# A decoder layer on eight cores: four of six weight subtractions move from GpSimd to VectorE, ScalarE copies the experts' results, and rows are sent between scalings

## The chip, the cores and the metric

The kernel runs on the eight cores of one Trainium2 chip. Every core computes four of the 32 batch elements (256 tokens of 256 numbers each) with all the weights, and no core waits for another. The metric is the device time in microseconds (us) of the slowest core. A core has five engines with instruction queues of their own: TensorE (PE in the profile; its weight loads are PEld), VectorE (DVE), ScalarE (ACT), GpSimd (POOL) and SyncE (SP, which issues DMAs). Each runs its queue strictly in order; the queues meet only in semaphores.

## What is computed

```python
x = layernorm(x + gated_linear_attention(x))          # first pass
q = x @ w_q; k, v = split(ctx @ w_kv)                 # second pass: 16 heads of 64
out = softmax(q @ k.T * scale) @ v
out = relu(out @ w_out1) @ w_out2
x = layernorm(x + layernorm(out) * gamma)
probs = softmax(x @ gate_w + gate_b)                  # third pass: 8 experts, 2 a token
gates, idx = top_k(probs, 2)
y_e = relu(x @ w1[e] + b1[e]) @ w2[e] + b2[e]
x = layernorm(x + sum over the token's two experts of gate * y_e)
```

## The kernel before

**Products.** TensorE multiplies in a reduced format, so each operand is split in two parts: ScalarE rounds it (the upper part) and VectorE or GpSimd subtracts that from the original (the lower part). `product` (L66 to L70) sums three matmuls of the parts. The weights of the experts are 16 pieces of 128x1024 numbers: pieces 0 to 7 are w1 of the eight experts, 8 to 15 their w2. `round_piece` (L2032) rounds a piece on ScalarE and `rest_piece` (L2037) subtracts, on the engine that it is given. The first matmul of the experts waits until all eight lower parts of w1 stand, and `results(0)` until those of w2 do.

**The second pass** works element by element, 0 to 3, and in each by eight pairs of heads, p = 0 to 7 (PAIRS = 8). For a pair TensorE makes scores, VectorE takes maxima, ScalarE the exponentials, VectorE the reciprocals of their sums (`reciprocals`, L1580), and GpSimd scales the exponentials in four instructions (L1212). Only then may TensorE transpose them (`probabilities_transposed`, L1310, which waits for `normal`) into two banks, named t*p*,0 and t*p*,1, that ScalarE and VectorE copy out, and multiply with the values (`weigh_values`, giving o*p*). In TensorE's queue the transposes of pair 7 stand ahead of a product for the next element's keys, of the value products of pairs 6 and 7, and of all that ends the element: `project_heads` ("h", 48 matmuls), `project_out` ("z", 12), then two normalisations whose variances VectorE hands to GpSimd for a power (L1230) and takes back.

**Routing of the element before** runs inside the next one. In element i, VectorE computes for element i-1 the gates after pairs 2 and 3, the blocks after pair 4 (`route_blocks`), and after pair 5 the places, `route_slots`, which ends with the semaphore `slots_made`. In its queue the reciprocals of pair 7 stand just ahead of `route_slots`, and the copy of t6,1 just behind it. After the scalings of all eight pairs GpSimd copies the rows (`copy_rows`) and sends them to their places in DRAM by four indirect DMAs (`dispatch`: two row tiles, two experts a token), after a wait for `slots_made`.

**The experts** take their tokens in 23 blocks of 128 rows. The first five (EARLY) hold rows of the first three elements only; VectorE lists them in `order_early`, and GpSimd gathers them while the last element ends. The routing of that element stands on the path: normalise, gate (`choice`), blocks, places, send, and then gather further blocks. For each block TensorE transposes the rows, makes the hidden layer and the results; VectorE copied the results out (`read_results`), and GpSimd scatters them. After block 1's scatter in GpSimd's queue come the gathers of blocks 5, 6 and 7.

**Where the subtractions stood before:** GpSimd had piece 0 after the sending in element 3, piece 6 after the five gathers, and 11, 12, 13 and 15 after the last `copy_rows`; VectorE had 1 after o6, 2 to 4 after o7 and `order_early`, 5 and 7 after h, 8 and 9 after the last normalisation, 10 ahead of the blocks, and 14 behind the places.

Of the kernel before, what the change touches and what calls it, by code (L numbers as in the profile page):

```python
# [24 lines left out]
ACT = mybir.ActivationFunctionType  # L25
# [961 lines left out]
def cross_attention_pass(nc, block, sems, shared, weights, router, experts, x, context, gamma, x_out, finish_before, before):  # L987
# [8 lines left out]
    B, T, D = x.shape  # L996
    INNER = weights.wq.hi.shape[2]
    DH = 64
    PAIRS = INNER // P
    KT = D // P  # L1000
    TT = T // P
# [35 lines left out]

    UNROUNDED = ("z", "l", "r")

    POOL_EXPERTS = (range(0, 1), range(6, 7))  # L1040

    def copied_by(unit):

# [26 lines left out]
    with ExitStack() as ctx:  # L1070
# [105 lines left out]
        @block.gpsimd  # L1176
        def _(pool):
            pool.wait_ge(before, 1)
            router.build(pool, shared.filled_all)
            for n in range(weights.needed["v"], len(pieces)):  # L1180
                weights.rest_piece(pool, n)

            def copy_rows(n):


                pool.wait_ge(router.sent, 16 * TOP * TT * n)
                nc.gpsimd.iota(rows[:, :, :, D:D + 1].bitcast(I32), pattern=[[router.TOKENS, TOP], [P, TT], [0, 1]], base=n * T,
                               channel_multiplier=1).then_inc(router.rows_made, 1)
                pool.wait_ge(x2_made, n * TT + TT + 1)
                nc.gpsimd.tensor_copy(rows[:, 1, :, 0:D], rows[:, 0, :, 0:D]).then_inc(router.rows_made, 1)  # L1190

            def dispatch(n):

                pool.wait_ge(router.rows_made, 2 * n + 2)
                pool.wait_ge(shared.filled_all, 16)
                pool.wait_ge(router.slots_made, TOP * (n + 1))
                for tt in range(TT):
                    for k in range(TOP):
                        t = n * TT + tt
                        nc.gpsimd.indirect_dma_start(shared.dispatched, bass.IndirectOffsetOnAxis(router.slot[k][:, t:t + 1], 0), rows[:, k, tt, :],  # L1200
                                                     None, bounds_check=shared.blocks * P - 1, oob_is_err=False).then_inc(router.sent, 16)

            for i in range(B):

                for p in range(PAIRS):
                    for j in range(2):
                        for tt in range(TT):
                            if j == 0 and tt == 0:
                                pool.wait_ge(recip_made, i * PAIRS + p + 2)
                                pool.sem_inc(pool_gate, 1)  # L1210
                            e = E[:, p % 4, j, tt, :]
                            ins = nc.gpsimd.tensor_scalar(e, e, recip[:, p % 4, j, tt:tt + 1], 1.0, ALU.mult, ALU.mult)  # L1212
                    ins.then_inc(normal, 1)
                if i > 0:
                    copy_rows(i - 1)
                    dispatch(i - 1)
                if i == B - 1:
                    for e in POOL_EXPERTS[0]:
                        experts.rest_piece(pool, e)

                    pool.wait_ge(router.sent, 16 * TOP * TT * i)
                    pool.wait_ge(router.ordered, 1)
                    pool.wait_ge(*heads_done)
                    for b in range(router.EARLY):
                        experts.gather(b)
                    for e in POOL_EXPERTS[1]:
                        experts.rest_piece(pool, e)
                for n in range(2):
                    pool.wait_ge(var_made, i * 2 + n + 2)
                    nc.gpsimd.tensor_tensor(rstd[:, n], var[:, n], neg_half[:], ALU.pow).then_inc(rstd_made, 1)  # L1230
            last_element["rows"] = lambda: copy_rows(B - 1)
            last_element["dispatch"] = lambda: dispatch(B - 1)

        @block.tensor
# [233 lines left out]
        def _(act):  # L1468
# [29 lines left out]

            EXPERTS = {f"t{PAIRS - 2},1": range(0, 2), f"o{PAIRS - 1}": range(2, 8), "h": range(8, 16)}

            def round_experts(unit):
                for e in EXPERTS.get(unit, ()):
                    experts.round_piece(act, e)
# [44 lines left out]
        def _(ve):  # L1550
            dve = nc.vector
# [175 lines left out]
                link(dve.tensor_tensor(r.part[:, 1], r.is_low[:], r.prob[:, :, 0:NE], ALU.mult))  # L1727
                link(dve.tensor_reduce(r.weight[:, :, n * TT:(n + 1) * TT], r.part[:], AX.X, ALU.add))

            EXPERTS = {f"o{PAIRS - 2}": (1,), f"o{PAIRS - 1}": (2, 3, 4), "h": (5, 7)}  # L1730

            def mark_blocks(first, count, hits):

# [309 lines left out]
def experts_pass(nc, block, sems, shared, weights, router, last_element, x, out, w_shape):  # L2043
# [7 lines left out]
    BATCH, T, D = x.shape  # L2051
# [5 lines left out]
    TT = TOKENS // P  # L2057
    GROUPS = 4
    GT = TT // GROUPS
    BLOCKS = shared.blocks  # L2060
    PLACES = TOP * TOKENS
    XB = weights.XB
    YB = 6
# [4 lines left out]
    with ExitStack() as ctx:  # L2068
# [17 lines left out]
        y_sb = sb("y_sb", [P, YB, D])  # L2086
# [18 lines left out]
        y_ps = sem("y_ps"); y_made = sem("y_made"); y_stored = [sem(f"y_stored{n}") for n in range(YB)]  # L2105
# [29 lines left out]
        def _(pool):  # L2135
# [14 lines left out]
                weights.gather(b)  # L2150

            last_element["rows"]()
            for e in (11, 12, 13, 15):
                weights.rest_piece(pool, e)

            for b in range(EARLY):
                pool.wait_ge(xb_loaded[b], 16)
            last_element["dispatch"]()
# [111 lines left out]
        def _(act):  # L2270
# [12 lines left out]
            def round_hidden(b):  # L2283
                act.wait_ge(t_ps, b + 1)
                if b >= 2:
                    act.wait_ge(y_ps, b - 1)
                nc.scalar.activation(flat(hT.hi[:, b % 2]), tps[:, b % 2], ACT.Copy).then_inc(hT_hi, 1)  # L2287

            def run(first, last):
                for b in range(first, last + 1):  # L2290
                    late = b + 2 in (EARLY, EARLY + 1)
                    if b + 2 < BLOCKS and not late:
                        round_rows(b + 2)
                    if b + 1 < BLOCKS and b + 1 != EARLY:
                        rectify(b + 1)
                    round_hidden(b)
                    if late:
                        round_rows(b + 2)
                    if b + 1 == EARLY:
                        rectify(EARLY)  # L2300
# [6 lines left out]
            last_element["act_exponentials"]()  # L2307
            round_rows(2)
            rectify(1)
            run(1, BLOCKS - 1)  # L2310


            for g in range(GROUPS):
# [6 lines left out]
        def _(ve):  # L2320
            dve = nc.vector
# [8 lines left out]
                dve.tensor_tensor(flat(hT.lo[:, b % 2]), tps[:, b % 2], flat(hT.hi[:, b % 2]).bitcast(F32),  # L2330
                                  ALU.subtract).then_inc(hT_lo, 1)

            def read_results(b):
                ve.wait_ge(y_ps, b + 1)

                if b >= YB:
                    ve.wait_ge(y_stored[b % YB], 16 * (b // YB))
                dve.tensor_copy(y_sb[:, b % YB], yps[:, b % 2, 0:D]).then_inc(y_made, 1)  # L2338

            def run(first, last, between):  # L2340
                for b in range(first, last + 1):
                    late = b + 2 in (EARLY, EARLY + 1)
                    if b + 2 < BLOCKS and not late:
                        rows_rest(b + 2)
                    if b < BLOCKS:
                        hidden_rest(b)
                    read_results(b - 1)
                    if late:
                        rows_rest(b + 2)
                    for do in between.get(b, ()):  # L2350
                        do()
# [9 lines left out]
            last_element["logits"]()  # L2361
            last_element["choice"]()
            rows_rest(2)
            weights.rest_piece(ve, 10)
            last_element["blocks"]()
            last_element["slots"]()
            weights.rest_piece(ve, 14)

            mark, total = last_element["mark"], last_element["sum"]
            run(1, BLOCKS, {1: [last_element["order_rest"], lambda: mark(1), lambda: total(1)], EARLY: [lambda: mark(2)], EARLY + 1: [lambda: total(2)],  # L2370
# [142 lines left out]
```

## Time and profile before

| | us |
|---|---|
| median of 3 runs | 550.09 (549.89 to 552.89) |
| the profiled execution | 551.61 |
| its span on the slowest core (core 7) | 549.9 |
| spans of the eight cores | 541.5 to 549.9 |
| busy in that span: PE, DVE, ACT, POOL | 416.4, 375.7, 250.2, 215.4 |

The first pass ends near 172 us of the span, elements 0 to 3 of the second pass take from there to about 407 us, and the experts' blocks from there to 524 us; sums and the last normalisation end the kernel. All times below are us from the start of the span, of core 7. A line of the timeline gives start, duration, engine, line of the kernel, operation, tiles and, in brackets, the idle time of the engine ahead of it and what ended it.

### The profile page before, as it was taken

The page shows a single profiled execution, that of the slowest core. Times are in us where ns is not written, and L with a number is a line of the kernel's source. Part 1 is how long each engine was busy: PE and PEld are TensorE (multiplying, and loading weights), DVE is VectorE, ACT ScalarE, POOL GpSimd, SP SyncE. Part 2 cuts the span into 40 slices and gives each one's busy share as a digit, 9 for nine tenths or more (in the row PEclk, how much of TensorE's full clock was granted, in tenths as well). Part 3 has the DMA queues.
Part 4 walks back from the last instruction along what each step waited for, and adds up shares of the span by engine and source line. Part 5 has one row for each costly group of instructions (what it writes and reads, how often), then busy time and mean ns, then how long its engine had stood idle before and what let it go on. Part 6 is the DMA issues. An engine that isn't in the chain of part 4 may idle for free.

```text
span 549.9 us, 8955 instructions; the slowest of 8 cores (541.5 to 549.9 us)
## 1 busy us (share of the span) xinstructions
PE 416.4 (76%) x2938; PEld 341.6 (62%) x2938; DVE 375.7 (68%) x873; ACT 250.2 (46%) x629; POOL 215.4 (39%) x315
## 2 busy tenths in 40 slices
PE   3228486694628999999899989997663899999910
PEld 3118385584618877987698769874642677777710
DVE  2995989899515676488938893888988545533335
ACT  7432424344234687348624852586821133333303
POOL 4541341415102455024523451346674555444212
PEclk9757879697766999999999999998876899999975
DMA  6526151522574200110011001199221221211042
GB/s 183 158 47 126 39 98 57 116 59 52 120 220 171 63 1 1 42 36 6 20 60 39 2 5 37 38 282 336 69 77 39 69 69 50 58 58 51 23 148 82
DMA packets 42616, 44.07 MB, mean 80 GB/s; under 512 B 4963, under 2 KB 37989, under 8 KB 42569
## 3 DMA queue, kind: packets, MB, share of 16 engines
q1 hardware_dynamic: 39596, 36.13, 24.3%
q0 software_dynamic: 2976, 7.38, 4.2%
q8 instruction: 25, 0.41, 0.3%
q14 instruction: 19, 0.16, 0.1%
HBM read 25.60 MB, written 11.47 MB: 67 GB/s over the span
## 4 chain that ended last, share of the span: by engine, by line
PE 45%; DVE 20%; ACT 4%; DMA 3%; issue 2%; POOL 1%; SPq 1%; DVEq 0%; ACTq 0%; POOLq 0%
PE c_ring L68 5%; PE c_ring L69 5%; PE c_ring L70 5%; PE c_score L1295 4%; PE c_ring L1330 3%; PE e_yps L68 3%; PE c_ring L1318 3%; PE e_hps L68 2%; PE e_yps L70 2%; PE e_yps L69 2%; DVE c_top L1576 2%; PE e_tps L2214 2%; PE e_hps L70 2%; DVE e_w_lo L2040 2%; PE e_hps L69 2%
## 5 line engine op out<-in xcount | busy, mean ns | idle before, releaser
L1212 POOL TENSOR_SCALAR c_E<-c_E,c_recip 128x256 f32<-128x256 f32 x128 | 58.9, 478 | 66.0 <-DVE c_recip L1582 66.0
L1490 ACT ACTIVATE c_E<-c_score,c_bias 128x256 f32<-128x256 f32 x128 | 59.0, 483 | 0.0
L2139 POOL DMA_INDIRECT expert_shares<-e_y_sb,e_xb x23 | 24.6, 1070 | 47.6 <-DVE e_y_sb L2338 46.3
L1318 PE MATMUL c_ring<-s_ident,c_E 128*128 128x128 f32 x256 | 36.8, 284 | 6.3 <-POOL c_E L1212 4.8
L1576 DVE TENSOR_REDUCE c_top<-c_score 128x4 f32<-128x1024 f32 x32 | 39.0, 1220 | 3.4 <-PE c_score L1295 3.1
L2330 DVE TENSOR_TENSOR e_hT_lo<-e_tps,e_hT_hi 128x512 fp32r<-128x512 f32 x23 | 15.9, 690 | 35.3 <-ACT e_hT_hi L2287 35.3
L1318 PEld LDWEIGHTS c_ring<-s_ident,c_E 128*128 128x128 f32 x256 | 28.6, 144 | 15.9 <-POOL c_E L1212 10.8
L1330 PE MATMUL c_ring<-c_PT,c_V 128*64 128x256 f32 x256 | 34.5, 396 | 0.4 <-DVE c_PT L1559 0.4
L2281 ACT ACTIVATE e_h_f<-e_hps 128x512 f32<-128x512 f32 x23 | 13.7, 597 | 40.2 <-PE e_hps L70 40.2
L515 PE MATMUL g_grp<-g_level_x,g_level_k_hi 128*128 128x256 f32 x128 | 26.3, 305 | 7.0 <-issue 5.9
L546 PE MATMUL g_grp<-g_ones_col,g_sq 128*128 128x1 f32 x32 | 7.4, 351 | 31.8 <-ACT g_sq L653 24.7
L68 PE MATMUL e_yps<-e_w_hi,e_hT_hi 128*128 x92 | 28.9, 314 | 0.0
L2023 POOL DMA_INDIRECT e_xb<-dispatched_rows,o_block_rows x23 | 25.1, 1090 | 9.1 <-issue 9.1
L2275 ACT ACTIVATE e_xbT_hi<-e_xps 128x256 fp32r<-128x256 f32 x23 | 8.8, 382 | 42.7 <-PE e_xps L2184 42.7
L1490 ACT ACTIVATION_READ_ACCUMULATOR c_E<-c_score,c_bias 128x1 f32 x128 | 27.6, 216 | 0.0
L546 PEld LDWEIGHTS g_grp<-g_ones_col,g_sq 128*128 128x128 f32 x32 | 7.1, 328 | 32.8 <-issue 32.8
L515 PEld LDWEIGHTS g_grp<-g_level_x,g_level_k_hi 128*128 128x128 f32 x128 | 22.0, 210 | 8.7 <-issue 6.8
L1476 ACT ACTIVATE c_PT<-c_ring 128x512 f32<-128x512 f32 x32 | 19.2, 601 | 17.2 <-PE c_ring L1318 17.2
L70 PE MATMUL e_yps<-e_w_hi,e_hT_lo 128*128 x92 | 26.5, 288 | 0.0
L69 PE MATMUL e_yps<-e_w_lo,e_hT_hi 128*128 x92 | 26.5, 288 | 0.0
L1230 POOL TENSOR_TENSOR c_rstd<-c_var,s_neg_half 128x2 f32<-128x2 f32 x8 | 5.6, 706 | 51.1 <-DVE c_var L1595 51.0
L381 POOL TENSOR_TENSOR g_base_k_lo<-g_base_f,g_base_k_hi 128x512 fp32r<-128x512 f32 x4 | 5.4, 1362 | 48.8 <-ACT g_base_q L620 48.8
(319 smaller groups left out, 1513.7 us busy)
## 6 DMA issues: line engine op xcount, KB each, us to landing
e_w_raw<-in_L_ffn_w_dram SPq DMA_DIRECT2D x16, 512.0 KB, 10.4
g_level_x<-g_level_q SPq DMA_DIRECT2D x16, 192.0 KB, 3.9
dispatched_rows<-s_unfilled SPq DMA_DIRECT2D x1, 3036.0 KB, 15.8
g_base_x<-g_base_q SPq DMA_DIRECT2D x16, 128.0 KB, 2.6
g_level_x<-g_level_q SPq DMA_DIRECT2D x16, 128.0 KB, 3.5
c_wkv_raw<-in_L_xattn_w_kv_dram SPq DMA_DIRECT2D x4, 512.0 KB, 8.7
e_share<-expert_shares SPq DMA_DIRECT2D x8, 256.0 KB, 5.3
g_x_in<-in_x_dram SPq DMA_DIRECT2D x4, 256.0 KB, 3.3
```

The costliest lines, as they stand in the source:

```text
L68: nc.tensor.matmul(out, w_at(w.hi), m_at(m.hi), start=first, stop=False, skip_group_check=True)
L69: nc.tensor.matmul(out, w_at(w.hi), m_at(m.lo), start=False, stop=False, skip_group_check=True)
L70: return nc.tensor.matmul(out, w_at(w.lo), m_at(m.hi), start=False, stop=last, skip_group_check=True)
L515: mm = nc.tensor.matmul(to[:, 256 * m:256 * m + 256], part_of(level_k, part_k)[:, lev, c * T + b * P:c * T + b * P + P], level_x[:, lev, p ...
L1212: ins = nc.gpsimd.tensor_scalar(e, e, recip[:, p % 4, j, tt:tt + 1], 1.0, ALU.mult, ALU.mult)
L1295: mm = nc.tensor.matmul(score[:, 2 * (p % 2) + j, tt, :], wpart[rows, p, tt * P:tt * P + P], mpart[rows, p, :], start=(wpart is qT.hi and ...
L1318: mm = nc.tensor.transpose(to[:, m * P:m * P + P], E[:, p % 4, j, tt, st * P:st * P + P], ident[:])
L1330: mm = nc.tensor.matmul(to[heads, 0:T], V[:, st, p, j, :], PT[:, p % 2, 2 * j + st, :], start=st == 0, stop=st == TT - 1, tile_position=(0 ...
L1490: ins = nc.scalar.activation(E[:, p % 4, j, tt, :], score[:, 2 * (p % 2) + j, tt, :], ACT.Exp, bias=bias[:, p % 4, j, tt:tt + 1], scale=SCALE,
L1576: dve.tensor_reduce(top[:, p % 4], score[:, 2 * (p % 2):2 * (p % 2) + 2], AX.X, ALU.max).then_inc(top_made, 1)
L2023: self.nc.gpsimd.indirect_dma_start(self.xb[:, position % self.XB, :], None, self.shared.dispatched, bass.IndirectOffsetOnAxis(self.router ...
L2139: nc.gpsimd.indirect_dma_start(shares, bass.IndirectOffsetOnAxis(xb[:, b % XB, D:D + 1].bitcast(I32), 0), y_sb[:, b % YB, :], None, bounds ...
```

## The change

Four things change. The subtractions: GpSimd keeps pieces 0 and 1, both after the sending in element 3; VectorE takes 2 (after t7,1), 3 (after o6), 4 to 6 (after o7 and `order_early`), 7 (after h), 8 and 9 as before, and 10 to 15 in one row ahead of the last element's blocks. ScalarE's roundings move to match. The results: ScalarE copies them out of their bank in place of VectorE. The sending: in elements 1, 2 and 3 the rows are copied after pair 5's scaling, the first row tile is sent (with the waits of `dispatch` in front) after pair 6's scaling, and the second after pair 7's. The early gathers: blocks 0 and 1 are gathered ahead of the last element's first power, 2 to 4 between its two powers. The diff, with its context cut:

```diff
@@ POOL, cross-attention pass @@
-    POOL_EXPERTS = (range(0, 1), range(6, 7))
+    POOL_EXPERTS = range(0, 2)
...
-            def dispatch(n):
+            def dispatch(n, parts=range(TT)):
                 pool.wait_ge(router.rows_made, 2 * n + 2)
                 pool.wait_ge(shared.filled_all, 16)
                 pool.wait_ge(router.slots_made, TOP * (n + 1))
-                for tt in range(TT):
+                for tt in parts:
...
                     ins.then_inc(normal, 1)
+                    if i > 0 and p == PAIRS - 3:
+                        copy_rows(i - 1)
+                    if i > 0 and p == PAIRS - 2:
+                        dispatch(i - 1, range(0, 1))
                 if i > 0:
-                    copy_rows(i - 1)
-                    dispatch(i - 1)
+                    dispatch(i - 1, range(1, TT))
                 if i == B - 1:
-                    for e in POOL_EXPERTS[0]:
+                    for e in POOL_EXPERTS:
                         experts.rest_piece(pool, e)
...
-                    for b in range(router.EARLY):
+                    for b in range(0, 2):
                         experts.gather(b)
-                    for e in POOL_EXPERTS[1]:
-                        experts.rest_piece(pool, e)
                 for n in range(2):
+                    if i == B - 1 and n == 1:
+                        for b in range(2, router.EARLY):
+                            experts.gather(b)
                     pool.wait_ge(var_made, i * 2 + n + 2)
@@ ScalarE, roundings @@
-            EXPERTS = {f"t{PAIRS - 2},1": range(0, 2), f"o{PAIRS - 1}": range(2, 8), "h": range(8, 16)}
+            EXPERTS = {f"t{PAIRS - 2},1": range(0, 3), f"t{PAIRS - 1},1": range(3, 6), f"o{PAIRS - 1}": range(6, 13), "h": range(13, 16)}
@@ VectorE, subtractions @@
-            EXPERTS = {f"o{PAIRS - 2}": (1,), f"o{PAIRS - 1}": (2, 3, 4), "h": (5, 7)}
+            EXPERTS = {f"t{PAIRS - 1},1": (2,), f"o{PAIRS - 2}": (3,), f"o{PAIRS - 1}": (4, 5, 6), "h": (7,)}
@@ POOL, experts pass @@
             last_element["rows"]()
-            for e in (11, 12, 13, 15):
-                weights.rest_piece(pool, e)
-
@@ ScalarE, experts pass @@
+            def read_results(b):
+                act.wait_ge(y_ps, b + 1)
+                if b >= YB:
+                    act.wait_ge(y_stored[b % YB], 16 * (b // YB))
+                nc.scalar.activation(y_sb[:, b % YB], yps[:, b % 2, 0:D], ACT.Copy).then_inc(y_made, 1)
...
-                    round_hidden(b)
+                    if b < BLOCKS:
+                        round_hidden(b)
+                    read_results(b - 1)
...
-            run(1, BLOCKS - 1)
+            run(1, BLOCKS)
@@ VectorE, experts pass @@
-            def read_results(b):
...
-                dve.tensor_copy(y_sb[:, b % YB], yps[:, b % 2, 0:D]).then_inc(y_made, 1)
...
-                    read_results(b - 1)
...
             rows_rest(2)
-            weights.rest_piece(ve, 10)
+            for e in range(10, 16):
+                weights.rest_piece(ve, e)
             last_element["blocks"]()
             last_element["slots"]()
-            weights.rest_piece(ve, 14)
```

## Rows read from the trace of the kernel before

**Rows 1.** page, part 4: the chain, shares of the span by engine.

```profile
PE 45%; DVE 20%; ACT 4%; DMA 3%; issue 2%; POOL 1%; SPq 1%; DVEq 0%; ACTq 0%; POOLq 0%
```

**Rows 2.** busy time per stretch: from:to, length, each engine (instructions), PE clock, DMA.

```profile
141.80:147.80 6.00, 5.98 (x29) 5.82 (x30) 2.62 (x6) 2.76 (x9) 0.70 (x2) 0.63 0.45 110
284.00:288.00 4.00, 4.00 (x34) 3.82 (x33) 0.85 (x2) 1.20 (x2) 0.00 (x0) 1.00 0.00 0
384.60:390.60 6.00, 6.00 (x48) 5.81 (x48) 5.83 (x16) 4.58 (x5) 3.85 (x3) 1.00 0.28 100
...
403.00:410.00 7.00, 6.72 (x26) 4.79 (x27) 5.61 (x14) 2.18 (x4) 3.89 (x4) 0.57 0.10 37
500.00:520.00 20.00, 20.00 (x123) 15.70 (x122) 6.44 (x13) 6.59 (x13) 6.51 (x7) 1.00 0.11 36
```

**Rows 3.** timeline of POOL, element 1, pairs 6 and 7 and the sending.

```profile
266.00 1.84 POOL L1212 TENSOR_SCALAR c_E<-c_E,c_recip 128x256 f32<-128x256 f32 x4 [1.22 <-DVE c_recip L1582]
270.37 1.88 POOL L1212 TENSOR_SCALAR c_E<-c_E,c_recip 128x256 f32<-128x256 f32 x4 [2.53 <-DVE c_recip L1582]
...
272.34 0.61 POOL L1190 COPY r_rows<-r_rows 128x512 f32<-128x512 f32 x1
274.03 1.25 POOL L1200 DMA_INDIRECT dispatched_rows<-r_rows,r_slot  x1 [1.09 <-DVE r_slot L1719]
275.55 0.98 POOL L1200 DMA_INDIRECT dispatched_rows<-r_rows,r_slot  x1 [0.27 <-issue]
```

**Rows 4.** timeline of DVE, element 1: pair 7's reciprocals, the last place.

```profile
270.00 0.17 DVE L1582 RECIPROCAL c_recip<-c_total 128x4 f32<-128x4 f32 x1
...
272.88 0.15 DVE L1719 SCALAR_TENSOR_TENSOR r_slot<-r_both,r_high 128x2 int32<-128x2 f32 x1
```

**Rows 5.** timeline of PE, element 1: pair 7's transposes, the next product.

```profile
272.51 0.66 PE L1318 MATMUL c_ring<-s_ident,c_E 128*128 128x128 f32 x4
...
274.37 0.36 PE L68 MATMUL c_ring<-c_cT_hi,c_wkv_hi 128*128 128x256 f32 x1
```

**Rows 6.** timeline of PE in the first pass: the matmuls after a gap.

```profile
141.82 0.77 PE L515 MATMUL g_grp<-g_level_x,g_level_k_hi 128*128 128x256 f32 x2 [4.48 <-issue]
```

**Rows 7.** groups by line, 340 to 550: busy us, mean ns, idle before.

```profile
L2035 ACT ACTIVATE e_w_hi<-e_w_raw 128x1024 fp32r<-128x1024 f32 x16 | 15.4, 1046 | 0.0
...
L2040 POOL TENSOR_TENSOR e_w_lo<-e_w_raw,e_w_hi 128x1024 fp32r<-128x1024 f32 x6 | 14.1, 2359 | 0.0
...
L2040 DVE TENSOR_TENSOR e_w_lo<-e_w_raw,e_w_hi 128x1024 fp32r<-128x1024 f32 x10 | 11.8, 1216 | 0.0
...
L2275 ACT ACTIVATE e_xbT_hi<-e_xps 128x256 fp32r<-128x256 f32 x23 | 8.8, 382 | 42.7 <-PE e_xps L2184 42.7
```

**Rows 8.** timeline of DVE, end of element 3 and its routing.

```profile
384.12 0.42 DVE L1571 TENSOR_TENSOR c_oT_lo<-c_ring,c_oT_hi 128x256 fp32r<-128x256 f32 x1
...
385.77 3.06 DVE L1737 SCALAR_TENSOR_TENSOR e_xb<-o_order,r_table 128x64 f32<-128x64 f32 x1
...
399.52 2.51 DVE L1595 TENSOR_SCALAR c_var<-c_mv 128x2 f32<-128x2 f32 x1
...
410.93 1.04 DVE L1662 TENSOR_TENSOR r_logit<-r_logit,r_peak 128x16 f32<-128x16 f32 x1
...
417.13 1.74 DVE L1680 TENSOR_SCALAR r_mask<-r_others 128x16 bf16<-128x16 f32 x1
...
422.80 0.36 DVE L1706 TENSOR_TENSOR r_reached<-r_rank,r_starts 128x64 f32<-128x64 f32 x2
...
424.81 0.15 DVE L1719 SCALAR_TENSOR_TENSOR r_slot<-r_both,r_high 128x2 int32<-128x2 f32 x1
...
429.63 0.42 DVE L2338 COPY e_y_sb<-e_yps 128x256 f32<-128x256 f32 x1 [2.60 <-PE e_yps L70]
```

**Rows 9.** timeline of POOL, element 3: an early gather, the second power.

```profile
393.44 1.95 POOL L2023 DMA_INDIRECT e_xb<-dispatched_rows,o_block_rows  x1 [0.27 <-issue]
...
405.39 0.69 POOL L1230 TENSOR_TENSOR c_rstd<-c_var,s_neg_half 128x2 f32<-128x2 f32 x1 [2.55 <-DVE c_var L1595]
```

More of the change, by code:

```diff
@@ L2331, in hidden_rest @@
                                   ALU.subtract).then_inc(hT_lo, 1)
-            def read_results(b):
-                ve.wait_ge(y_ps, b + 1)
-                if b >= YB:
-                    ve.wait_ge(y_stored[b % YB], 16 * (b // YB))
-                dve.tensor_copy(y_sb[:, b % YB], yps[:, b % 2, 0:D]).then_inc(y_made, 1)
             def run(first, last, between):
```

## Prediction

> **What bounds the kernel now.** I read the chain of waits first: PE has 45% of it and DVE 20%, POOL hardly any [rows 1]. So a change on POOL counts only where PE or DVE waits for it. The busy time per stretch says where that can be. In the experts' steady run PE is busy for 20.00 of 20.00 us, and late in an element for 4.00 of 4.00, both at full clock [rows 2]: there nothing is to be gained, and every us for which PE is kept waiting is lost. What can be gained lies between 384 and 430, where DVE carries the routing and the subtractions, and the DVE timeline shows it stalled: small instructions that take 0.15 to 0.4 us elsewhere take 3.06, 2.51, 1.04 and 1.74 [rows 8]. They end when a POOL subtraction (2.36 us each [rows 7]) ends.
>
> **Part 1, the sending between scalings (elements 1 to 3).** The send after pair 6's scaling carries the wait for the places, and pair 7's scaling is queued behind it. The two timelines of element 1 decide: pair 6's scaling ends at 267.84 (266.00 + 1.84) [rows 3], but the last place is written at 272.88 + 0.15 = 273.03, behind pair 7's reciprocals, which are made at 270.0 [rows 4]. Today POOL takes those at 270.37 and sends afterwards. After the change it waits; the first send starts at 274.03, about 1.0 after the place, and the second ends at 275.55 + 0.98 = 276.53 [rows 3]. Pair 7's scaling then starts at 276.5 in place of 270.4.
>
> DVE may be earlier: with no scaling beside it the place instructions of the last routing take 422.80 to 424.96, 2.2 us [rows 8], where those of element 1 take 270.09 to 273.03, 2.9 [rows 4]. That gives 275.7 as the early end, and I take it. The copy of the rows (0.61) fits in POOL's 1.22 idle us before pair 6's scaling [rows 3]; it costs nothing; without that gap it would be 0.6.
>
> PE follows. Today its transposes of pair 7 start at 272.51, 0.26 after the scaling ends at 272.25, and the keys' product behind them at 274.37 [rows 3, 5]. After the change: 275.7 + 1.88 + 0.26 = 277.8, eight transposes of 0.93 in all, product at 278.8: **4.4 us late** (5.2 with the late end). PE's queue holds nothing to fill the wait, and from there to the end of the element it is busy without a gap [rows 2], so all of it reaches the end.
>
> A gap of about 5 us also costs clock. After PE's 4.48 us gap in the first pass [rows 6] the 6 us that follow have a mean granted clock of 0.63 [rows 2]: as the levels are 1.2 and 2.4 GHz, 4.4 us at the lower one, which loses 2.2 us of work. From 403 to 410, after a like gap, the mean is 0.57 over 7 us: 3.0 lost. The lower end is zero, if the clock holds. I take 2.2, the row with the gap nearest in length and dense matmuls behind it.
>
> Sum for each of elements 1 and 2: 4.4 + 2.2 = 6.6 (4.4 to 8.2). For both: **+13.2 (8.8 to 16.4)**.
>
> The sends could be dearer. A gather that POOL issued while DVE subtracted took 1.95 against 0.98 for a send [rows 9, 3]. Beside DVE's copies and small work of this place I take the sends' own rows; the other end adds 1.9 an element. The Trainium skill, page "SBUF — State Buffer", section "Who interferes with whom", says that a VectorE instruction with two SBUF inputs contends with a GpSimd instruction that reads SBUF, not with one that only writes there. If writing descriptors is such writing, by that rule the dearer end falls away; the 1.95 us gather beside a subtraction speaks against it.
>
> **Part 2, the end of element 3.** Here DVE, not PE, is last, and it has slack to give. The same stall (about 5.2, with half-clock transposes about 1 more) comes ahead of o6 and o7, and three roundings (1.05 each [rows 7]) now stand ahead of o6 on ACT, some 1.1 of which, by estimate, do not fit in the wait. So o7's lower part, today done at 384.54 [rows 8], comes about 7.3 later, at 391.8. From there to the end of the first variance DVE needs today 402.03 - 384.54 = 17.5, of which 2.85 and 2.34 are stalls under POOL's pieces 0 and 6 [rows 8] and five subtractions 6.1 [rows 7]. The stalls go (POOL's two pieces now run before), one subtraction goes too: 17.5 - 5.2 - 1.2 = 11.1, so 402.9. PE's chain is as long: the first projection takes 6.0 at full clock [rows 2], up to 3.0 more after a gap, and behind it come 12 matmuls of the same kind (3.0 at the lower clock) and a copy, a subtraction and statistics, about 2.5 by estimate from instructions of 0.4 to 0.8: 403.3 to 406.3. If POOL's pieces hit DVE's pieces 2 and 3, one of 2.36 more. Late by 1.3 to 6.7; I take **+3.5**.
>
> Between the two powers stand now three gathers. At the price of a send (0.98 and 0.27 between [rows 3]) they are 3.8 us, where POOL idles 2.55 today [rows 9]; the normalisation waits for the rest: **+1.2** (at the 1.95 of the dear gather +4.1).
>
> **Part 3, the last routing.** Between logits and mask DVE is stalled four times by POOL's four pieces, 1.04 first and 1.74 last [rows 8] (four rows), 5.6 beyond their own time: -5.6. In return six subtractions in place of one stand ahead of the blocks: 5 x 1.2 [rows 7] = +6.0. Little hides them, as TensorE's ranks take a fraction of one: **+0.4**. The lock is traded for work of equal length.
>
> **Part 4, the first blocks.** After the places (424.96) DVE subtracts piece 14 (1.2) and later waits 2.60 for the first results, then copies them (0.42) [rows 8], before it lists the next blocks. Piece 14 is done earlier now, so the results start before the places, and ACT copies: 1.2 + 2.6 + 0.4 = **-4.2**, kept only if PE's block 1 follows at once (by estimate -2.5 if the clock is as low as from 403 to 410 [rows 2]). The next gathers and PE move with it.
>
> **Part 5, copies on ACT.** 23 copies of about 0.38 (its reading of a like bank [rows 7]) in a stretch where ACT is busy 6.59 of 20.00 us [rows 2]. Nobody waits for ACT there; without that cover it would be 23 x 0.38 = 9 us. At the very end 0.38 takes the place of 0.42: **0**.
>
> **Sum.** 13.2 + 3.5 + 1.2 + 0.4 - 4.2 = **+14.1**. The profiled execution took 551.61 with a span of 549.9, 1.7 around it, and stands 1.5 above the median of 550.09. So 565.7 for such an execution, and 564.2 against the median: I say **564**.
>
> **Rivals.** *Short stall:* the clock holds through the waits and element 3 loses only 1.3. Then 8.8 + 1.3 + 1.2 + 0.4 - 4.2 = +7.5, **557.6**. For it: element 3's slack on DVE is large, and the clock's price is read off two gaps alone. Against: behind both of them the clock was low [rows 2, 6].
>
> *Collisions:* the sends take the dear price, the clock loses 3.0 each time, POOL's two pieces lock DVE out in element 3: 16.4 + 6.7 + 1.2 + 0.4 - 2.5 = +22.2, **572.3**, and up to 3.8 more with dear sends. For it: the 1.95 us gather. Against: few two-input instructions of DVE stand beside the sends.
>
> *The other side, faster:* pair 7's scaling is not held, as the places come first. This is one mechanism, the place of `slots_made` against pair 6's scaling, and it decides from the point where the last place stands 3.5 us (276.53 - 273.03) before pair 7's scaling, at 266.9 in place of 273.03. Then part 1 is nil, element 3's two stalls and one piece are won back as far as PE's chain lets them (-5), and the sum is -5 + 1.2 + 0.4 - 4.2 = -7.6: **542.5**. Against: DVE's queue is not reordered, and its reciprocals of pair 7 stand ahead of the places.
>
> *The change does not do what it says:* rows do go out between scalings, yet no send starts earlier than today; that is in the forecast.
>
> **Chances.** Forecast (559 to 569) 0.58; short stall 0.2; collisions 0.14; faster 0.05; gains and losses within 0.5% of each other 0.03. The range runs from the short stall to the collisions, 557 to 572. A difference of 0.5% (2.8 us) is about what a measurement of this kernel can tell from none: faster 0.05, same 0.03, slower 0.92.
>
> **What would show each step.** In the changed profile: in elements 1 to 3 POOL's first send about 1 us after the last place, and pair 7's scaling behind the second send; a PE wait of 5 us ahead of the transposes for POOL, and a clock at half behind it. DVE's instructions of the choice at 0.2 us each, and six subtractions ahead of the blocks. Results of block 0 on PE before the places. The blocks' steady run as today. I am wrong if PE's transposes of pair 7 do not wait in elements 1 and 2, if the clock stays at 1.00 behind the wait, or if element 3 keeps the whole 7 us.

## The result and the profile after

The changed kernel takes **572.03 us** (median of 4 runs, 568.87 to 579.14) against 549.99 (549.29 to 552.89) for the kernel before on the same chip: a ratio of 1.035 with an interval of 1.026 to 1.043. Whatever the kernel, some executions fall into a slower state, most of them with a lower clock on the cores of one die (here the one of 579.14, two of the four of e2_send_only, and the profiled ones of the e5 kernel and of e9), and every ratio and interval leaves these out: this one is of 565.55 (a fifth run), 568.87, 570.06 and 574.01. The forecast was 564 us, with a range of 557 to 572. So the sign and the place were right and the size too small: the median lies at the upper edge of the range, outside the band of 559 to 569 that had the forecast's own chance, and beside the 572.3 of the rival *collisions*. Which of that rival's conditions came about stands below, with the account of the prediction.

The profiled execution took 574.01 us. First the list of its cores (span, mean granted TensorE clock):

```profile
core 4: 572.3 us, clock 0.860
...
core 7: 557.5 us, clock 0.880
die 0 (median of its cores): 560.4 us, clock 0.877
```

The page's shares of the chain, and from its groups the one of the transposes (busy us, mean ns, idle time ahead and what ended most of it), in the changed kernel and then in the kernel before:

```profile
PE 46%; DVE 15%; issue 5%; POOL 4%; DMA 4%; ACT 4%; SPq 1%; POOLq 0%; DVEq 0%; ACTq 0%
...
L1322 PE MATMUL c_ring<-s_ident,c_E 128*128 128x128 f32 x256 | 38.8, 297 | 21.2 <-POOL c_E L1212 20.6
```

```profile
L1318 PE MATMUL c_ring<-s_ident,c_E 128*128 128x128 f32 x256 | 36.8, 284 | 6.3 <-POOL c_E L1212 4.8
```

POOL and "issue" went from 1% and 2% of the chain [rows 1] to 4% and 5%. PE's idle time ahead of the transposes that GpSimd's scaling ended is 20.6 us (4.8 before). The difference is about three times 5.3, once for each element that has a sending.

The timelines of element 1 on core 4, the slowest, show one of the three. GpSimd, from pair 6's scaling on:

```profile
268.04 1.85 POOL L1212 TENSOR_SCALAR c_E<-c_E,c_recip 128x256 f32<-128x256 f32 x4 [2.97 <-DVE c_recip L1586]
269.96 0.62 POOL L1190 COPY r_rows<-r_rows 128x512 f32<-128x512 f32 x1
271.11 1.85 POOL L1212 TENSOR_SCALAR c_E<-c_E,c_recip 128x256 f32<-128x256 f32 x4 [0.54 <-DVE c_recip L1586]
278.65 1.25 POOL L1200 DMA_INDIRECT dispatched_rows<-r_rows,r_slot  x1 [5.68 <-issue]
280.21 0.98 POOL L1200 DMA_INDIRECT dispatched_rows<-r_rows,r_slot  x1 [0.30 <-issue]
281.20 1.85 POOL L1212 TENSOR_SCALAR c_E<-c_E,c_recip 128x256 f32<-128x256 f32 x4
```

The first two scalings are those of pairs 5 and 6, with the copy of the rows between them; then come the wait, two sends, and only then pair 7's scaling. VectorE in the same stretch, pair 7's reciprocals and the last place:

```profile
275.13 0.17 DVE L1586 RECIPROCAL c_recip<-c_total 128x4 f32<-128x4 f32 x1
...
277.20 0.15 DVE L1723 SCALAR_TENSOR_TENSOR r_slot<-r_both,r_high 128x2 int32<-128x2 f32 x1
```

Pair 7's reciprocals were ready at 275.30, and their scaling started 5.9 us later. PE's first matmuls behind the wait, and then the busy time per stretch (from:to, length, PE, PEld, DVE, ACT, POOL, granted clock, DMA) of the same core; a granted clock of 1.00 is TensorE's upper level, 2.4 GHz, and 0.50 its lower one, 1.2 GHz:

```profile
283.10 1.11 PE L1322 MATMUL c_ring<-s_ident,c_E 128*128 128x128 f32 x4 [5.40 <-POOL c_E L1212]
```

```profile
278.00:283.00 5.00, 0.00 (x0) 0.00 (x0) 1.67 (x7) 0.13 (x1) 4.03 (x6) 0.89 0.15 56
284.00:286.00 2.00, 2.00 (x12) 2.00 (x11) 0.69 (x1) 0.60 (x1) 1.25 (x2) 0.50 0.18 68
286.00:288.00 2.00, 2.00 (x10) 1.63 (x11) 0.00 (x0) 0.34 (x1) 0.00 (x0) 0.50 0.23 76
288.00:290.00 2.00, 2.00 (x17) 1.04 (x13) 1.02 (x2) 0.65 (x2) 0.00 (x0) 0.82 0.00 0
290.00:292.00 2.00, 2.00 (x19) 2.00 (x18) 0.52 (x2) 0.65 (x2) 0.00 (x0) 1.00 0.00 0
```

Before the change PE had 33 matmuls in the 4 us behind these transposes (274 to 278 of core 7) and 34 in 4 us late in the element [rows 2], both at full clock; now it has none for 5 us, then 22 in 4 us at 0.50. The chain of waits tells the same story (start, us, what); it passes from VectorE's places through GpSimd's sends to the scaling and PE:

```profile
277.29 0.07 DVE r_slot L1723
...
278.65 0.31 POOL dispatched_rows L1200
...
280.21 0.98 POOL dispatched_rows L1200
281.18 0.02 issue
281.20 1.85 POOL c_E L1212 x4
283.06 0.04 issue
283.10 1.97 PE c_ring L1322 x8
```

**By stages.** Every kernel can be cut at the same instructions of GpSimd: the second power of elements 0, 1 and 2, the first and second power of element 3, the first send of the last routing, the gather of block 5. Medians over the eight cores of the profiled execution, us:

| kernel | element 1 | element 2 | element 3 to 1st power | to 2nd power | to send | to gather 5 | to the end |
|---|---|---|---|---|---|---|---|
| before | 54.28 | 54.27 | 54.10 | 3.28 | 20.47 | 11.01 | 112.54 |
| after | 60.54 | 60.59 | 59.47 | 4.61 | 19.50 | 9.12 | 112.67 |
| e1_send_undone | 54.28 | 54.28 | 55.38 | 4.75 | 20.57 | 8.67 | 113.34 |
| e2_send_only | 60.65 | 60.63 | 57.67 | 3.28 | 20.47 | 11.88 | 112.67 |
| e3_filler | 58.72 | 58.17 | 56.56 | 4.61 | 20.58 | 8.86 | 113.18 |
| e4_wait_only | 56.17 | 55.12 | 56.56 | 4.75 | 20.58 | 9.39 | 113.67 |
| e8_four_sends | 63.58 | 62.34 | 59.06 | 4.85 | 20.57 | 9.49 | 113.48 |
| e7_gathers_ahead | 54.27 | 54.27 | 55.41 | 3.18 | 20.22 | 9.40 | 113.00 |
| e6_copies_only | 54.27 | 54.27 | 54.05 | 3.28 | 20.47 | 11.85 | 112.93 |
| e5_dve_all | 54.28 | 54.27 | 52.07 | 3.27 | 19.79 | 9.59 | 113.06 |
| e5_again | 54.29 | 54.28 | 52.23 | 3.27 | 19.85 | 9.56 | 113.55 |
| e9_copies_back | 54.28 | 54.28 | 51.55 | 3.27 | 19.79 | 9.62 | 113.69 |

After against before: +6.3, +6.3, +5.4, +1.3, -1.0, -1.9, +0.1, in all +16.5 (the median span of a core rose from 545.9 to 560.65, +14.8). The slowest core has +22.4: its stages give +17.3, and the other 5.1 stand before any changed instruction. Element 0 ends at 244.67 on core 4 of the changed kernel, at 239.58 on core 7 of the one before. In either kernel that moment differs by 10 to 15 us between cores (230.5 to 240.0 before, 229.2 to 244.7 after), and the latest core sets the time.

### The profile page after: what moved, and what is told of

Same layout as the page of the kernel before. It is cut to its first block, busy times and chain, and to the rows that moved or that the text cites. A ratio compares the mean times of both kernels' runs of the same rounds, so it can differ in the third digit from the quotient of the medians.

```text
span 572.3 us, 8958 instructions; the slowest of 8 cores (556.1 to 572.3 us)
## 1 busy us (share of the span) xinstructions
PE 430.9 (75%) x2938; PEld 353.2 (62%) x2938; DVE 362.8 (63%) x854; ACT 257.9 (45%) x652; POOL 205.5 (36%) x311
## 4 chain that ended last, share of the span: by engine, by line
PE 46%; DVE 15%; issue 5%; POOL 4%; DMA 4%; ACT 4%; SPq 1%; POOLq 0%; DVEq 0%; ACTq 0%
PE c_ring L68 5%; PE c_ring L69 5%; PE c_ring L70 5%; PE c_score L1299 4%; PE c_ring L1322 4%; PE c_ring L1334 3%; PE e_yps L68 2%; DVE e_w_lo L2044 2%; PE e_hps L68 2%; POOL c_E L1212 2%; DMA c_wkv_raw<-in_L_xattn_w_kv_dram 2%; PE e_yps L70 2%; PE e_yps L69 2%; PE e_tps L2215 2%; PE e_hps L70 2%
## 5 line engine op out<-in xcount | busy, mean ns | idle before, releaser
L1322 PE MATMUL c_ring<-s_ident,c_E 128*128 128x128 f32 x256 | 38.8, 297 | 21.2 <-POOL c_E L1212 20.6
L1322 PEld LDWEIGHTS c_ring<-s_ident,c_E 128*128 128x128 f32 x256 | 30.6, 151 | 30.5 <-POOL c_E L1212 26.0
L2143 POOL DMA_INDIRECT expert_shares<-e_y_sb,e_xb x23 | 23.3, 1015 | 44.9 <-ACT e_y_sb L2294 39.8
L1334 PE MATMUL c_ring<-c_PT,c_V 128*64 128x256 f32 x256 | 37.0, 419 | 0.0
L1563 DVE COPY c_PT<-c_ring 128x512 f32<-128x512 f32 x32 | 21.9, 684 | 18.0 <-PE c_ring L1322 17.3
L1200 POOL DMA_INDIRECT dispatched_rows<-r_rows,r_slot x16 | 16.6, 1037 | 35.6 <-DVE r_slot L1723 26.7
```

Of the source, the lines that this page charges most:

```text
L1322: mm = nc.tensor.transpose(to[:, m * P:m * P + P], E[:, p % 4, j, tt, st * P:st * P + P], ident[:])
L1334: mm = nc.tensor.matmul(to[heads, 0:T], V[:, st, p, j, :], PT[:, p % 2, 2 * j + st, :], start=st == 0, stop=st == TT - 1, tile_position=(0 ...
L2143: nc.gpsimd.indirect_dma_start(shares, bass.IndirectOffsetOnAxis(xb[:, b % XB, D:D + 1].bitcast(I32), 0), y_sb[:, b % YB, :], None, bounds ...
```

## The experiments

My theory: the send holds pair 7's scaling, PE waits for it with nothing else in its queue, and the clock falls; the rest of the change is small and of both signs. The rivals: the subtractions, moved onto VectorE, are what costs; or the sends cost by collisions and not by their wait. All edits are to the changed kernel, save where another is named. A ratio is against the kernel before.

**e1_send_undone**: the sending goes back behind all the scalings.

```diff
-                    if i > 0 and p == PAIRS - 3:
-                        copy_rows(i - 1)
-                    if i > 0 and p == PAIRS - 2:
-                        dispatch(i - 1, range(0, 1))
                 if i > 0:
-                    dispatch(i - 1, range(1, TT))
+                    copy_rows(i - 1)
+                    dispatch(i - 1)
```

> The changed kernel with copy_rows and all four sends back behind pair 7's scaling; the subtractions, ScalarE's copies and the split gathers stay. Theory (the sends hold pair 7's scaling): elements 1 and 2, measured from the second power of one element to that of the next, fall from 60.7 us (before: 54.3) to 54.3 each; element 3 falls from 64.1 to 57 to 59, since the stall goes but pieces 0 and 1 now run beside order_early; what stands behind the second power keeps the 3.8 us that it won. In all 2 us below to 2 us above the kernel before, so 548 to 552. Rival (the loss lies in the subtractions and gathers, the sending costs a few us): 560 or more, with elements 1 and 2 still above 58.

Measured: 554.34 us, ratio 1.006 (1.002 to 1.010). Elements 1 and 2 are back at 54.28, as in the kernel before, so the sending is all of part 1, and nearly all of the loss. The total is above the 548 to 552 expected: element 3 keeps +1.3 and the second power +1.5, 60.1 for both where 57 to 59 was expected. Why element 3 does not come out even or faster stands in VectorE's timeline of the slowest core of this run:

```profile
387.11 1.22 DVE L2041 TENSOR_TENSOR e_w_lo<-e_w_raw,e_w_hi 128x1024 fp32r<-128x1024 f32 x1
...
388.57 5.51 DVE L1764 TENSOR_TENSOR o_waiting<-r_count,o_ends 128x64 f32<-128x64 f32 x1
...
417.59 0.17 DVE L1670 TENSOR_TENSOR r_prob<-r_exps,r_recip 128x16 f32<-128x16 f32 x1
...
419.35 6.89 DVE L2041 TENSOR_TENSOR e_w_lo<-e_w_raw,e_w_hi 128x1024 fp32r<-128x1024 f32 x6
```

and GpSimd's:

```profile
389.18 4.82 POOL L2041 TENSOR_TENSOR e_w_lo<-e_w_raw,e_w_hi 128x1024 fp32r<-128x1024 f32 x2
```

The first instruction of `order_early`, 0.22 us of work, ends at 394.08, when both of GpSimd's subtractions are done (394.00). It started 0.6 us ahead of them, beside GpSimd's last send, and what held it there is not shown; but in e5 below, where no subtraction follows the sends, it takes 0.21 beside the same send (core 0). The two lines further down are part 3: the choice at 0.17 an instruction with no stall, and six subtractions in a row.

**e2_send_only**: the kernel before with only the early copy and send of the diff.

> The kernel before with only the sending changed: rows copied after pair 5's scaling, the first row tile sent after pair 6's, the second after pair 7's. Theory: elements 1 and 2 rise from 54.3 to 60.7 us each, as in the changed kernel; element 3 rises by 3 to 6; nothing else moves. In all 16 to 19 above the kernel before, 566 to 569. Rival (the sending costs little): within 4 us of the kernel before, elements 1 and 2 below 56.

Measured: 571.34 us (568.61 to 583.64), with the kernel before at 551.66 on that chip. The sending alone makes elements 1 and 2 as long as the whole change does (60.65 and 60.63), and costs 3.6 in element 3. What comes behind is as in the kernel before. The rival that VectorE's added subtractions cost most of the time falls with these two runs.

**e3_filler**: PE multiplies without use while it waits, into a bank that the transposes then overwrite.

```diff
+                if n > 0 and p == PAIRS - 1:
+                    to = bank(n, f"t{p},0")
+                    for _ in range(42):
+                        nc.tensor.transpose(to[:, 0:P], ident[:], ident[:])
```

> The changed kernel, where TensorE fills its wait for pair 7 in elements 1 to 3 with 42 transposes of the identity (about 5 us at full clock) into the bank that the real transposes overwrite; nothing that is kept comes of them. Theory (the clock is a part of the price): the matmuls behind the wait run at full clock, elements 1 and 2 fall from 60.7 to about 57.9 us each (5.7 us at the lower clock is 2.9 of work lost), element 3 by 0 to 3; 5.7 to 9 us in all. Rival (only the wait counts, what follows is not slower for it): no difference, 60.7 each, or more if the filler itself stands in the way.

Measured: 564.2 us, ratio 1.021 (1.013 to 1.029). PE's timeline (core 6) and its stretches behind the wait:

```profile
273.32 4.81 PE L1319 MATMUL c_ring<-s_ident 128*128 128x128 f32 x42
278.78 1.09 PE L1326 MATMUL c_ring<-s_ident,c_E 128*128 128x128 f32 x8 [0.66 <-POOL c_E L1212]
```

```profile
280.00:282.00 2.00, 2.00 (x19) 1.65 (x20) 0.71 (x2) 0.67 (x2) 0.98 (x1) 1.00 0.30 110
...
284.00:286.00 2.00, 2.00 (x19) 2.00 (x19) 0.58 (x2) 1.09 (x2) 0.00 (x0) 1.00 0.00 0
```

The scaling is as late as in the changed kernel (it starts 36.5 us into element 1 in both), and the matmuls without use are done 0.66 us ahead of what PE waits for, but the clock stays at 1.00. That parts the loss: elements 1 and 2 are still 4.4 and 3.9 longer than in the kernel before, which is the wait, and 1.8 and 2.4 shorter than in the changed one, which is the clock. Element 3 is 2.9 shorter, but not by the clock alone: there GpSimd's subtractions meet other instructions of VectorE, and the longest is held for 2.08 us (core 6), where the changed kernel has one of 5.58.

**e4_wait_only**: between the scalings of pairs 6 and 7 stands only the wait for the places; all four sends follow behind.

```diff
-                        dispatch(i - 1, range(0, 1))
+                        pool.wait_ge(router.slots_made, TOP * i)
                 if i > 0:
-                    dispatch(i - 1, range(1, TT))
+                    dispatch(i - 1)
```

> The changed kernel, where GpSimd still waits for the places ahead of pair 7's scaling but sends nothing there: all four sends stand behind that scaling. It parts the wait from the sends. Theory (both hold the scaling, one after the other): the scaling starts right at the places, about 3.8 us sooner than in the changed kernel and 2 later than before; elements 1 and 2 take 54.3 + 2 plus up to 2 for the clock, 56 to 58 us, about 10 us less than the changed kernel in all. Rival (the wait alone is the price, the sends are nearly free): 59 to 61 each. Rival (the sends alone): 54.3 each.

Measured: 557.06 us, ratio 1.010 (1.006 to 1.014). Against the kernel before, elements 1 and 2 lose 1.9 and 0.9 in place of 6.3; the second is below the 56 to 58 us expected, for a reason that I did not find. GpSimd's and PE's rows of element 1 (core 3):

```profile
272.70 1.84 POOL L1212 TENSOR_SCALAR c_E<-c_E,c_recip 128x256 f32<-128x256 f32 x4 [4.90 <-DVE r_slot L1723]
```

```profile
274.60 1.42 PE L1322 MATMUL c_ring<-s_ident,c_E 128*128 128x128 f32 x8 [2.06 <-POOL c_E L1212]
```

The scaling starts with the last place, and PE waits 2.06. So most of the hold is the issue of the two sends: in the changed kernel the scaling ends 5.7 us after the last place (283.05 - 277.35), of which 1.85 are its own work, 1.3 pass before the first send starts and 2.5 are the two sends, and PE waits 5.40.

**e8_four_sends**: all four sends between the two scalings.

```diff
-                        dispatch(i - 1, range(0, 1))
-                if i > 0:
-                    dispatch(i - 1, range(1, TT))
+                        dispatch(i - 1)
```

> The changed kernel with all four sends between the scalings of pairs 6 and 7. Theory (each send adds its issue to the hold): elements 1 and 2 rise from 60.6 us by two sends of 0.98 + 0.3, 2.5 us each, to 63 each, element 3 by 2.5: some 7.5 us above the changed kernel. Rival (the hold is one wait, whatever stands behind it): 60.6 each.

Measured: 578.23 us (two runs), ratio 1.045 (1.039 to 1.052). Two sends more cost 3.0 and 1.8 in elements 1 and 2, against 2.5 by the sends' own rows [rows 3]. Element 3 is 0.4 shorter and not 2.5 longer: GpSimd's subtractions come right behind pair 7's scaling there, and VectorE's piece 2 meets only the second of them (on core 0 it takes 3.06 us, against 5.58 on core 7 of the changed kernel).

**e7_gathers_ahead**: e1, with all five early gathers ahead of the first power again.

```diff
-                    for b in range(0, 2):
+                    for b in range(router.EARLY):
                         experts.gather(b)
...
-                    if i == B - 1 and n == 1:
-                        for b in range(2, router.EARLY):
-                            experts.gather(b)
```

> The kernel with the sends undone (e1_send_undone), with all five early gathers ahead of the first power, as before the change. Theory (the second power waits for three gathers): the distance between the two powers falls from 4.7 to 3.3 us, the first power does not move as GpSimd idles ahead of it for 4.3 us, too short for all three gathers (3.8) only by what VectorE's subtractions add to them: 0 to 1.5 later. In all 0 to 1.4 us below e1. Rival (the gathers ahead push the first power back by as much): no difference.

Measured: 552.43 us, ratio 0.997 (0.993 to 1.000). The second power comes after 3.18 in place of 4.75, and element 3 is no longer for it (55.41 and 55.38). The three gathers between the powers cost 1.6 and buy nothing.

**e5_dve_all**: e7, and VectorE takes GpSimd's two pieces as well, behind `project_heads`.

```diff
-                    for e in POOL_EXPERTS:
-                        experts.rest_piece(pool, e)
...
-            EXPERTS = {f"t{PAIRS - 1},1": (2,), f"o{PAIRS - 2}": (3,), f"o{PAIRS - 1}": (4, 5, 6), "h": (7,)}
+            EXPERTS = {f"t{PAIRS - 1},1": (2,), f"o{PAIRS - 2}": (3,), f"o{PAIRS - 1}": (4, 5, 6), "h": (7, 0, 1)}
```

> The kernel with the sends undone (e1_send_undone), and further: all five early gathers ahead of the first power, and pieces 0 and 1 subtracted by VectorE behind piece 7, so that GpSimd subtracts nothing. In e1 the first instruction of order_early took 5.51 us, behind both pieces of GpSimd. Theory (that stall is a lock, and it is late on the path): element 3 up to its first power falls from 55.4 us to 50 to 52.5, since 5.3 of stall go and two subtractions of 1.2 come, half of them in VectorE's wait for z; the second power follows after 3.3 in place of 4.7. In all 5 us below e1, 2 to 3 below the kernel before, about 549. Rival (TensorE's projections, not VectorE, are last there): element 3 keeps 54 or more, and only the 1.4 us of the gathers is won.

Measured: 546.65 us, ratio 0.987 (0.983 to 0.991). Element 3 falls by 3.3 against e7 to 52.07, 2.0 under the kernel before, though VectorE has 2.4 us more work: the hold that e1 showed was on the path. In this measurement the version is faster than both kernels, than the one before by 1.3%. I ran the same kernel again:

> The same kernel as e5_dve_all once more, beside e9_copies_back, for the comparison: 1.3% below the kernel before, as at first.

Measured: 551.22 us, ratio 0.995 (0.991 to 1.000). The stages repeat within 0.5 us, the total does not to the same degree. Their sums stand 3.6 (e5_dve_all) and 2.9 us (e5_again) under the kernel before; some half per cent is what the stages and the second time agree on, and the rest of the first one's 1.3% no stage explains.

**e6_copies_only**: the kernel before with only the copies of the results moved to ScalarE.

```diff
+                nc.scalar.activation(y_sb[:, b % YB], yps[:, b % 2, 0:D], ACT.Copy).then_inc(y_made, 1)
...
-                dve.tensor_copy(y_sb[:, b % YB], yps[:, b % 2, 0:D]).then_inc(y_made, 1)
```

> The kernel before with only the copying of the experts' results on ScalarE. Theory (VectorE's wait for the first results and its copy of them, 3.0 us, lie ahead of its listing of blocks): from the last routing's first send to the gather of block 5 it takes 2 to 3 us less than the 11.0 of before, the rest stays; 548 to 549.5. Rival (the chain there runs over TensorE's first results, which still wait for piece 14): no difference within 0.5 us. Rival (ScalarE is slower with them in the steady run): the blocks' stretch of 112.5 us grows.

Measured: 551.78 us, ratio 0.999 (0.996 to 1.002). The 2 to 3 us that I expected did not come: the gather of block 5 is no earlier (11.85 against 11.01; in the kernel before it lies between 10.5 and 12.1 from core to core).

**e9_copies_back**: e5 with the copies back on VectorE.

```diff
-                nc.scalar.activation(y_sb[:, b % YB], yps[:, b % 2, 0:D], ACT.Copy).then_inc(y_made, 1)
...
+                dve.tensor_copy(y_sb[:, b % YB], yps[:, b % 2, 0:D]).then_inc(y_made, 1)
```

> The fastest kernel so far (e5_dve_all) with the copying of the experts' results back on VectorE; it stands beside e5 on the same chip. Theory (the gain of the first blocks comes from the subtractions that are done before the places, so that block 0's results start early; the copies add nothing): from the last routing's first send to the gather of block 5 within 0.6 us of e5's 9.6, in all no difference within 0.3%. Rival (both are needed, as VectorE's copy and its wait stand ahead of the listing of blocks): 1 to 3 us more there.

Measured: 546.63 us, ratio 0.988 (0.981 to 0.995). The gather of block 5 is where it is with the copies on ScalarE (9.62 and 9.59). What then moved it in the changed kernel? It stands in GpSimd's queue behind the four sends and the scatters of blocks 0 and 1. The scatter of block 1 in the kernel before (core 7), in e6 (core 3), in the changed kernel (core 4) and in e9 (core 7):

```profile
436.41 0.97 POOL L2139 DMA_INDIRECT expert_shares<-e_y_sb,e_xb  x1 [4.40 <-DVE e_y_sb L2338]
```

```profile
431.16 0.97 POOL L2139 DMA_INDIRECT expert_shares<-e_y_sb,e_xb  x1 [4.41 <-ACT e_y_sb L2293]
```

```profile
458.98 0.97 POOL L2143 DMA_INDIRECT expert_shares<-e_y_sb,e_xb  x1 [1.29 <-ACT e_y_sb L2294]
```

```profile
422.45 0.97 POOL L2134 DMA_INDIRECT expert_shares<-e_y_sb,e_xb  x1 [1.86 <-DVE e_y_sb L2330]
```

GpSimd waits 4.4 us for block 1's results, whichever engine copies them, and 1.3 to 1.9 once the last lower part is made before the places. It is the time at which PE may start the results that counts. PE's first matmul of block 0's results in the changed kernel (core 4) waits for the six subtractions and starts 4.9 us before the first send at 451.39:

```profile
446.45 0.39 PE L2226 MATMUL e_yps<-e_b_rows,r_ones 3*128 x1 [1.55 <-DVE e_w_lo L2044]
```

In e6 it starts 0.5 us behind the first send (421.01 and 420.53).

## Why the prediction was right, and where not

**What bounds the kernel, and part 1: right, and near in size.** The forecast for an element was 4.4 of wait and 2.2 of clock, 6.6; the runs gave 6.3 twice, with 4.4 and 3.9 of wait and 1.8 and 2.4 of clock (e3). The mechanism is shown from both sides (e1, e2). The dear price of the sends did not come: 1.25 and 0.98 us, as in the kernel before [rows 3]. Gathers beside subtractions were dear once more (1.46 and 1.91 us at 417.03 and 418.79 of the changed kernel, where VectorE subtracts from 416.32 on).

**The time came out beside that of the rival *collisions*, but its mechanism did not come about as a whole.** Of its three conditions one did: GpSimd's two pieces hold VectorE in element 3. The sends were not dear, and the clock cost 1.8 and 2.4 and not 3.0. That 572.03 stands beside 572.3 is chance: the stages give 16.5 of the 22.2 that the rival had, and the moment at which a core ends element 0, which was in no forecast, gives the slowest core 5.1 more.

**Part 2 was mis-sized: +3.5 forecast, +5.4 measured.** The step that failed is "The stalls go (POOL's two pieces now run before)". They do not run before; they run beside VectorE's piece 2. VectorE and GpSimd at the end of element 3, changed kernel, core 7 (element 3 as long as the median):

```profile
391.49 5.58 DVE L2044 TENSOR_TENSOR e_w_lo<-e_w_raw,e_w_hi 128x1024 fp32r<-128x1024 f32 x1
...
398.46 0.41 DVE L1575 TENSOR_TENSOR c_oT_lo<-c_ring,c_oT_hi 128x256 fp32r<-128x256 f32 x1
...
411.47 0.17 DVE L1599 TENSOR_SCALAR c_var<-c_mv 128x2 f32<-128x2 f32 x1
```

```profile
391.30 4.68 POOL L2044 TENSOR_TENSOR e_w_lo<-e_w_raw,e_w_hi 128x1024 fp32r<-128x1024 f32 x2
```

```profile
398.93 0.58 PE L68 MATMUL c_ring<-c_oT_hi,c_w_hi 128*128 128x256 f32 x1 [5.12 <-DVE c_oT_lo L1575]
```

Piece 2 takes 5.58 in place of 1.2 and ends with GpSimd's second piece (395.98) and its own work; the lower parts of o6 and o7 stand behind it, and TensorE waits 5.12 us for them ahead of `project_heads`. I had such a collision at the upper end only, and as 2.36, one piece of GpSimd's; it was 4.4. So o7's lower part ends 46.6 us into the element (398.87 - 352.25) where it took 36.4 before (384.54 [rows 8] - 348.13): 10.2 late, not 7.3, so the other terms of the 7.3 were too large or partly hidden. From there to the first variance it is 12.8 us, where I had said 11.1 after 17.5: VectorE waits 1.51 us there, until 407.49, for ScalarE's rounding of what the first projection made, and that projection ran at a clock of 0.50 from 398 to 402. Together 10.2 - 4.7 = 5.5.

The Trainium skill, page "SBUF — State Buffer", section "Who interferes with whom", says that a VectorE instruction with two SBUF inputs contends with a GpSimd instruction that reads SBUF, and calls the contention an exclusive lock. The rows above agree, and give a price beyond one instruction: the hold lasted through two of GpSimd's in a row, here and in e1.

**The second power: right**, +1.3 against +1.2, and e7 shows that the three gathers are the cause.

**Part 3: near.** -1.0 in the median of the cores (19.50), +0.1 on the slowest of them and in e1 (20.57), against +0.4. The stalls went and six subtractions came, as forecast. The 1.1 us between the two values stand ahead of the logits, where VectorE waits for TensorE: its matmuls there had a granted clock of 0.50 on core 4 (432.8 to 434.8) and 1.00 on core 7 (418 to 420).

**Part 4 was mis-sized, and two of its three terms were not on the path: -4.2 forecast, -1.9 measured** (-2.8 on core 7). The wait of 2.60 and the copy of 0.4 on VectorE held its list of blocks, but the gather that needs the list stood behind block 1's scatter, and that waited longer (e6: both terms gone, nothing gained). What remains is piece 14 done earlier, and it can gain only up to the point where the sends and scatters of GpSimd's own queue are last.

**Part 5: right.** Copies on ScalarE cost and gain nothing (e6, e9).

**What was not in the sum**: the time at which a core ends element 0. The terms by stages come to 16.5 against my 14.1; the slowest core adds 5.1 that no changed instruction made. Whether the medians of the runs hold as much of it, as one profiled execution shows, is open.

## What to carry to other kernels

Before an instruction with a wait is put into a queue, look at who waits for what stands behind it: here 2.5 us of sends and the wait in front of them, nothing in themselves, held a scaling for which the bounding engine had no other work, and each hold cost half as much again in clock. When work moves between two engines that block each other, move all of it or keep the two apart in time; the whole move (e5) gained some half per cent, and with the leftover pair of subtractions (e7) the interval still reaches the kernel before. A wait that goes is worth only the distance to the next one in the queue of the engine that acts on it.

## What the runs showed of the hardware

- Beside two GpSimd subtractions in a row a VectorE instruction was held through both: 5.51 us for 0.2 us of work (e1), 5.58 and 5.62 for 1.2 (changed kernel, cores 7 and 4), with GpSimd busy for 4.7 to 4.8. It is not always so: beside the four in a row of the kernel before, each held instruction ended with one subtraction (1.04 us the first, 1.74 the last [rows 8]), and in e4 (core 3) the first subtraction held one instruction for 2.09 and the second the next for 2.39. What decides between the two is not shown.
- After PE had waited 5.40 us the granted clock was 0.50 for the next two stretches of 2 us, and 1.00 again only from 290 on; after the 2.06 us wait of e4 it was 0.50 from 276 to 278 as well. Matmuls without use in the wait kept it at 1.00 and gave back 1.8 and 2.4 us in elements 1 and 2.
- From the last place (277.35) to the start of the first send it took 1.3 us, and the two sends with their 0.3 between them another 2.5: the indirect DMAs that GpSimd issued here, of 128 rows each, occupied its queue for 0.97 to 1.25 us apiece, and for 1.46 and 1.91 where VectorE subtracted beside them.
